# An image-transformer block on 8 cores: the first norm's last diagonal on GpSimd, and half of one image's attention values behind the other image's scores

## What was changed

The high diagonal of the class token's group (4) is made by GpSimd, as a third one after groups 1 and 3, and no longer by ScalarE between two `coarse` operations. On TensorE the second half (`m == 1`) of image 1's values is issued after the scores of image 0 in place of ahead of them; the semaphore that tells ScalarE that the values are there is raised after that second half. ScalarE's and VectorE's lists in the attention are unchanged.

```diff
@@ scalar
             for j in range(NR):
                 s.activation(coarse[:, j, :], d[:, j, :], ACT.Copy, scale=small[:, 3, j:j + 1]).then_inc(coarse_ready, 1)
-                if j in (0, 2):
-                    high_diagonal(j + 2)
+                if j == 0:
+                    high_diagonal(2)
@@ gpsimd
             pool.wait_ge(sd_ready, 1)
-            for j in (1, 3):
+            for j in (1, 3, 4):
                 nc.gpsimd.tensor_scalar(diag_hi[:, j, :], ident, small[:, 2, j:j + 1], None, ALU.mult).then_inc(diag_hi_pool, 1)
@@ tensor
             for j in range(NR):
-                pe.wait_ge((diag_hi_act, diag_hi_pool)[j % 2], j // 2 + 1)
+                if j in (0, 2):
+                    pe.wait_ge(diag_hi_act, j // 2 + 1)
+                else:
+                    pe.wait_ge(diag_hi_pool, (None, 1, None, 2, 3)[j])
                 pe.wait_ge(coarse_ready, j + 1)
...
-            def values(b):
-                for m in range(2):
+            def values(b, halves=(0, 1)):
+                for m in halves:
                     for k in range(DT):
                         ins = mm(kv_banks(b)[2][:, m * D:(m + 1) * D], xT[:, k, b, 1 + m * P:1 + (m + 1) * P],
                                  win[:, k, 2 * D:3 * D], start=(k == 0), stop=(k == DT - 1))
-                ins.then_inc(v_psum, 1)
+                if m == 1:
+                    ins.then_inc(v_psum, 1)
...
             pe.wait_ge(v_taken, 1)
-            values(1)
+            values(1, (0,))
...
             score_products(0, range(HGROUPS))
+            values(1, (1,))
             pe.wait_ge(ohT_taken, 2)
             pe.wait_ge(sum_ready, 1)
```

## The computation

```python
def reference(x, cls_tok, L0_attn_in_proj_w, ...):
    h = _L0_tok_ref(x)                       # Sobel magnitudes, summed over channels
    h = concatenate([broadcast_to(cls_tok, ...), h], axis=1)      # 257 tokens of 256
    h = h + _L0_attn_ref(_layernorm(h), in_proj_w, in_proj_b, out_w, out_b)
    h = h + _L0_ffn_ref(_layernorm(h), w1, conv_w, conv_b, w2)
    return h

def _layernorm(x, axis=-1, eps=1e-05):
    m = jnp.mean(x, axis=axis, keepdims=True)
    v = jnp.var(x, axis=axis, keepdims=True)
    return (x - m) / jnp.sqrt(v + eps)

def _L0_attn_ref(x, in_proj_w, in_proj_b, out_w, out_b):
    energy = jnp.linalg.norm(x, axis=-1)
    _, topk_idx = jax.lax.top_k(energy, k)   # 27 query tokens of each image
    q = (q_tok @ Wq.T + bq).reshape(B, k, H, hd)
    kk = (x @ Wk.T + bk).reshape(B, S, H, hd)
    v = (x @ Wv.T + bv).reshape(B, S, H, hd)
    attn = jax.nn.softmax(jnp.einsum('bqhd,bshd->bhqs', q, kk) / math.sqrt(hd), axis=-1)
    ctx = jnp.einsum('bhqs,bshd->bqhd', attn, v).reshape(B, k, E)
    ...
```

## The kernel as it stood

| what | value |
| --- | --- |
| time, median of 3 runs | 178.58 us (178.43 to 178.59) |
| the profiled execution: its time, its span on the slowest core | 178.01 us, 176.2 us |
| TensorE busy | 145.2 us, 82% of the span |
| VectorE busy | 141.7 us, 80% |
| ScalarE busy | 107.3 us, 61% |
| GpSimd busy | 5.4 us, 3% |
| a high diagonal on ScalarE, on GpSimd | 0.39 us, 0.78 us |
| shares of the chain that ended last | TensorE 53%, VectorE 29%, ScalarE 5%, issue 5%, DMA 5% |

### One profiled run, no edit

How to read it: one execution, slowest core, us unless ns; L and a number is a source line. 1 busy time by engine, 2 the same in 40 slices (tenths; PEclk the granted TensorE clock), 3 DMA queues, 4 the chain that set the end, 5 groups by cost and what they waited for, 6 DMA issues and landing times.

```text
span 176.2 us, 1967 instructions; the slowest of 8 cores (174.0 to 176.2 us)
## 1 busy us (share of the span) xinstructions
PE 145.2 (82%) x640; PEld 101.2 (57%) x640; DVE 141.7 (80%) x295; ACT 107.3 (61%) x195; POOL 5.4 (3%) x9
## 2 busy tenths in 40 slices
PE   0079999999999996999629889996689699987980
PEld 0045565556554563564427569975568388866780
DVE  0388899999999999999998987579458718798572
ACT  2300799499977888995942954464527516972560
POOL 0000000000000000000000200000000000170000
PEclk9999999999999999999966999999999969999997
DMA  5998991000000000000000000000000000000004
GB/s 129 222 314 152 337 322 24 0 2 4 0 0 2 0 0 0 0 4 0 0 2 0 0 0 4 0 0 0 0 4 4 0 0 0 0 0 0 4 0 120
DMA packets 4062, 7.25 MB, mean 41 GB/s; under 512 B 850, under 2 KB 2516, under 8 KB 4052
## 3 DMA queue, kind: packets, MB, share of 16 engines
q1 hardware_dynamic: 3748, 6.80, 14.0%
q10 hardware_dynamic: 304, 0.33, 0.7%
HBM read 6.60 MB, written 0.53 MB: 40 GB/s over the span
## 4 chain that ended last, share of the span: by engine, by line
PE 53%; DVE 29%; issue 5%; ACT 5%; DMA 5%; SPq 0%; DVEq 0%
PE psum L1341 20%; PE psum L1356 11%; DVE arena L414 8%; PE psum L1621 6%; DMA img<-x 5%; DVE arena L411 3%; PE psum L1654 2%; PE psum L1499 2%; DVE red L557 2%; DVE token L722 2%; PE psum L1575 1%; DVE arena L778 1%; DVE red L563 1%; PE psum L1519 1%; PE psum L1411 1%
## 5 line engine op out<-in xcount | busy, mean ns | idle before, releaser
L411 DVE TENSOR_TENSOR arena<-arena 128x768 f32<-128x768 f32 (+2 forms) x33 | 25.6, 798 | 0.7 <-ACT arena L1004 0.6
L1341 PE MATMUL psum<-img,cst 128*128 128x512 f32 (+1 forms) x32 | 13.1, 535 | 10.0 <-DMA img<-x 10.0
L1356 PE MATMUL psum<-arena,nident 128*128 128x512 f32 (+1 forms) x48 | 18.4, 498 | 1.2 <-DVE arena L414 1.2
L414 DVE SCALAR_TENSOR_TENSOR arena<-arena 128x768 f32<-128x768 int16 (+8 forms) x25 | 19.1, 792 | 0.3 <-ACT arena L1017 0.3
L1621 PE MATMUL psum<-arena,w1q 128*128 128x257 f32 x64 | 15.7, 410 | 0.4 <-DVE arena L763 0.4
L1341 PEld LDWEIGHTS psum<-img,cst 128*128 128x128 f32 x32 | 6.4, 206 | 14.8 <-issue 14.4
L1621 PEld LDWEIGHTS psum<-arena,w1q 128*128 128x128 f32 x64 | 13.2, 207 | 2.8 <-issue 0.6
L414 DVE SCALAR_TENSOR_TENSOR arena<-img 128x768 f32<-128x768 f32 x8 | 7.6, 955 | 8.5 <-DMA img<-x 7.9
L414 DVE SCALAR_TENSOR_TENSOR arena<-psum,cw,arena 128x512 f32<-128x512 f32 x13 | 9.8, 751 | 5.6 <-ACT arena L1169 4.7
L1356 PEld LDWEIGHTS psum<-arena,nident 128*128 128x128 f32 x48 | 8.2, 189 | 8.0 <-issue 4.3
L1356 PE MATMUL psum<-arena,cst 128*128 128x512 f32 (+1 forms) x32 | 12.0, 488 | 0.3 <-ACT square_r L1043 0.3
(11 more groups left out here) (229 smaller groups left out, 332.8 us busy)
## 6 DMA issues: line engine op xcount, KB each, us to landing
stage<-w SPq DMA_DIRECT2D x2, 1024.0 KB, 18.4
img<-x SPq DMA_DIRECT2D x4, 387.0 KB, 7.6
img<-x SPq DMA_DIRECT2D x1, 774.0 KB, 11.1
win<-w_in SPq DMA_DIRECT2D x1, 768.0 KB, 19.6
cst<-const SPq DMA_DIRECT2D x1, 715.5 KB, 12.5
wout<-w_out SPq DMA_DIRECT2D x1, 256.0 KB, 12.5
out<-out SPq DMA_DIRECT2D x2, 128.0 KB
out<-out ACTq DMA_DIRECT2D x2, 128.0 KB
```

What stands on the lines that cost most here:

```text
L411: return v.tensor_tensor(o, a, b, op)
L414: return v.scalar_tensor_tensor(out=o, in0=a, scalar=s, in1=b, op0=op0, op1=op1)
L1341: ins = mm(dst, weight[:, :], src[:, a:b, :], start=start, stop=stop)
L1356: ins = mm(dst, weight[:, :], src[:, first - a:last - a, :], start=start, stop=stop, skip_group_check=more)
```

## Expected

No engine alone was taken as the limit; the wait ending last counts. Norm 0.0 plus attention 0.7 us on 178.58 gave 179.3 us, range 178.8 to 179.7.

## Measured

Change in run time: +0.95%.

The changed kernel took 180.2 us in the median (179.15 to 192.03, 7 runs) beside 178.13 us for the kernel before (177.8 to 178.59, 7 runs). The largest value is a run in which four cores of one die ran at a granted clock of 0.84 to 0.91; with such runs left out the ratio to the kernel before is 1.0095, with a 95% interval from 1.0067 to 1.0123. The change makes the kernel about 1.7 us slower (1.2 to 2.2) by this measurement.

The account below looks back on a forecast made before the run.

Parts of the forecast that it names:

- The mechanism: Attention: the later second half of image 1's values delays ScalarE's copy, and the exponentials queued behind it start late.
- the late start of the exponentials: Attention, ScalarE: copy of the values from about 116.45 to 117.05 us, exponentials behind it, 0.75 us later than before.
- The norm: Norm: taking 0.39 us of diagonal from ScalarE gains 0.0 us, since the path runs through VectorE without a gap.
- one row-to-row gap of 0.02 us: Norm, VectorE: one quotient ends at 99.66 us, the next two run from 99.68, so they were taken as back to back.
- the scores of image 0 would start some 0.85 us earlier: Attention, TensorE: these scores end near 115.5 us in place of 116.4, and VectorE's maxima gain as much.
- Two of the four query operations: Attention: the first two masked-query operations end near 113.7 us, when the first half of image 1's values ends too.
- half of the values: Attention, TensorE: image 1's values take about 1.8 us, half of them 0.9; the second half ends near 116.4 us.
- That the delay stays to the end: From attention to the feed-forward part each step depends on the last, so about 0.7 us of delay stays.

Follow-up runs that it names:

- second measurement: The changed kernel itself measured again, unaltered, beside the kernel before: 179.43 us beside 177.98 us, ratio 1.0072 (1.0050 to 1.0093).

## Looking back

### Why the prediction was right in direction and too small

The forecast was 179.3 us, 0.7 us slower, with 179.7 as its upper bound. Measured were ratios of 1.0095 (1.0067 to 1.0123) and 1.0072 (1.0050 to 1.0093), 1.7 and 1.3 us slower. The mechanism was the one forecast. What failed was the size of one term, the late start of the exponentials (0.75 us forecast, 1.16 us measured), and a term that was not in the sum: the slowest core lost more than the mean core.

**The main cause.** The second half of image 1's values now comes behind the scores of image 0. ScalarE's list still has the copy of these values ahead of the exponentials of image 0, so the exponentials wait for it although their scores and maxima are ready. The first exponential started 4.53 us behind the start of the masked queries in place of 3.37. With TensorE's order untouched and four extra copies ahead of the exponentials, which made them as late (4.50 us), the kernel was slower by 2.2 us (ratio 1.0126, 1.0084 to 1.0167); with the copy moved behind the second exponential, and two of the other image's score groups issued without waiting for it, the split values cost nothing (0.9987, 0.9962 to 1.0013). The Trainium skill, "PSUM — Partial Sum Buffer", section "Engine vs sequencer instructions", calls the queues of ScalarE, VectorE and GpSimd strictly first in, first out, and the trace agrees: ScalarE sat idle 4.20 us ahead of a 0.60 us copy, in the last 1.0 us of them with the maxima for the exponentials behind it ready.

**The norm: 0.0 predicted, 0.13 us gained.** Taking ScalarE's diagonal away did close a small gap: from the first quotient to the root of the energies it was 4.70 us before and 4.56 us with the third diagonal on GpSimd and nothing else changed, and from the first diagonal to the root 6.24 and 6.11 us. The prediction took one row-to-row gap of 0.02 us as proof that VectorE never waited for TensorE, but before, the last two quotients took 0.89 us on the chain, 0.45 each, and afterwards three took 1.18 us, 0.39 each. A joined row of a chain can hide such stalls. In the time of the kernel with this part alone it is not to be seen (ratio 0.9994, 0.9970 to 1.0018). GpSimd's third diagonal disturbed VectorE little: its low diagonals kept their median of 0.28 us, the longest took 0.39 us (before 0.31). The Trainium skill, "SBUF — State Buffer", section "SBUF: two separate sides", tells of an exclusive lock on a port pair shared by VectorE in its fast modes and GpSimd. The traces show no sign of it that matters here: GpSimd's three diagonals took 0.60 to 0.66 us each on the slowest core, and on six of the others one of them took 0.77 us, as one of two did before (0.78); no run shows whether a lock is behind that.

**The start of the exponentials: +0.75 us predicted, +1.16 measured.** This is the term of the sum that failed. The step was that the scores of image 0 would start some 0.85 us earlier, end near 115.5, and the rest follow. Their end moved from 3.49 to 3.00 us behind the start of the queries, only 0.49 us. Two of the four query operations ended when the first half of the values did, as forecast, but 0.14 us passed from there to the first product, with TensorE idle; and started on an idle TensorE, the eight score products took 1.98 us on the chain where they had taken 1.75 right behind the values. These 0.37 us are the difference. The later pieces were as predicted: half of the values 0.88 us (predicted 0.9), the copy 0.60 us, the exponentials at once behind it.

**That the delay stays to the end: right.** Between cores of both kernels with the same pattern of the granted clock, the time from the norm's first diagonal to the end is 1.1 us longer in the means (79.3 against 78.2 us without a stretch at half clock), close to the 1.14 us found at the class weights of image 0 less the norm's 0.13 us. From the class weights to the residual's first product it was 8.85 and 8.86 us on the slowest cores of the two.

**What was not in the sum: TensorE's clock and the slowest core.** A core with a stretch at 0.5 (1.2 GHz) behind the attention takes 1.4 to 1.8 us more than one without, in both kernels, and the slowest core was one with it in all eight profiled executions of this study. On the changed kernel's slowest core it lay on the residual and the idle matmuls, on that of the kernel before on the first feed-forward products (0.57 from 140 to 144 us). The windows of TensorE on the changed kernel's slowest core, columns being window, its length, busy time and count, granted clock, DMA share, GB/s:

```profile
core 0: us, PE busy (x), PEclk, DMA share, GB/s
126.00:130.00 4.00, 2.75 (x28) 1.00 0.00 0
130.00:134.00 4.00, 3.54 (x10) 0.63 0.01 4
134.00:140.00 6.00, 6.00 (x20) 0.68 0.01 3
```

Ahead of the fall TensorE had been busy 2.75 of 4 us in short products and transposes. The place of the stretch moved, but its cost hardly did. Nor did it become more frequent: 4 of 8 cores before, 5 and 4 of 8 in two profiles of the change, and 2 of 8 with the new attention order alone. Over all executions with the clock of every core on record, 211 of 376 cores had one before and 81 of 136 with the change (mean clock under 0.97). The Trainium skill, "TensorE: Matmul & The Clock Gate", section "What's actually happening", says that the gate follows how busy TensorE has been recently and that one kernel varies from run to run; the traces agree, since cores that run one program side by side differ in it. It adds scatter of some 1.5 us to each core, against an effect of 1.1 us, and only the slowest core is timed. Before, the cores with such a stretch were 0.8 us longer than the others in the mean (175.2 against 174.4 us); with the change they were 2.2 us longer (176.9 against 174.7 us), so it now falls on cores that are late anyway. The slowest core lay 1.25 us above the mean core before, and 2.0 and 1.6 us above it in the two measurements of the change. The mean core lost 1.0 us (174.91 against 175.90 us in the second measurement), and the 0.4 to 0.75 us by which the slowest core stands further out bring it to the 1.3 and 1.7 us measured. Why the stretch falls on other cores is not shown.

### What to carry to other kernels

When work is moved later on one engine, follow each of its consumers in that consumer's own list: what stands behind it there is delayed too, even work whose inputs have just been made earlier. Ask also what else the next engine waits for; here even the corrected order, with the copy behind the second exponential, gained nothing (ratio 0.9987), since VectorE's base row, ahead of the weights in its list, then waited for two transposes on TensorE. And when a group of matmuls is moved up to where its operands have only just been made, count the handover: 0.37 us of an advance of 0.85 us were lost, 0.14 us with TensorE idle and 0.23 us because the products no longer followed other work without a break. Where the slowest of several cores is timed, ask also whether a change puts a scattered loss on the late cores.

### What the runs showed that was not expected

- Idle matmuls meant to keep the clock up came onto the path when the clock was low all the same. With the clock at half for the first 3.4 us of them, 26 took 7.51 us, where a core of the same execution at full clock needed 5.88, and the last transposes of the second norm started 0.87 us later behind the scaled rows. With 12 of the 26 left out this loss was 0.12 us on a core with a low clock there.
- What a stretch at half clock costs hangs on what it covers: a short one between about 135 and 139 us, while the second norm on VectorE and ScalarE held the path, cost nothing (with 12 idle matmuls left out), and one as long on the first feed-forward products cost 1.6 us.
- The same program can lose more on its slowest core than on its mean core, here 1.4 us against 1.0 us in one measurement, although the mean cost among cores with the same clock pattern was 1.1 us with or without a stretch at half clock.
